# Graph attention: operand scales computed in the spectral stage, a shorter passage from gathered to dense scores, and the next block's first tile projected inside the dense phase

**Profiler page.** How to read it: one execution, slowest core, us unless ns; L and a number is a source line. 1 busy time by engine, 2 the same in 40 slices (tenths; PEclk the granted TensorE clock), 3 DMA queues, 4 the chain that set the end, 5 groups by cost and what they waited for, 6 DMA issues and landing times. The chain is left out here.

```text
span 2581.0 us, 36506 instructions
## 1 busy us (share of the span) xinstructions
PE 2101.8 (81%) x12614; PEld 1196.6 (46%) x12614; DVE 1651.1 (64%) x4961; ACT 1082.7 (42%) x1984; POOL 279.3 (11%) x292
## 2 busy tenths in 40 slices
PE   5666123288988487979896998999999999999988
PEld 3443123265634344444434775444445666544446
DVE  5666988876588797676766666664455444443347
ACT  2223001014766254545444443774444444343336
POOL 0000000000066001010101111441111000000000
PEclk9999556589999598989898999999999999999999
DMA  6000000000000000000001224000000000000003
GB/s 237 1 1 1 0 33 33 1 1 1 1 1 1 27 2 1 1 1 1 1 1 33 93 83 164 0 17 0 0 0 33 0 0 0 17 0 0 0 0 131
DMA packets 20822, 59.23 MB, mean 23 GB/s; under 512 B 3731, under 2 KB 12819, under 8 KB 16339
## 3 DMA queue, kind: packets, MB, share of 16 engines
q1 hardware_dynamic: 18582, 49.22, 5.5%
q0 software_dynamic: 2112, 8.39, 0.9%
HBM read 42.89 MB, written 14.71 MB: 22 GB/s over the span
## 5 line engine op out<-in xcount | busy, mean ns | idle before, releaser
L2220 ACT ACTIVATE gate<-ps,lstm_bias,lstm_scale 128x512 f32<-128x512 f32 (+1 forms) x504 | 353.1, 723 | 373.9 <-PE ps L2186 352.9
L2186 PE MATMUL ps<-state,wh 128*128 128x512 f16 (+1 forms) x1728 | 322.4, 346 | 0.0
L2175 PE MATMUL ps<-T,wx 128*128 x1392 | 304.4, 377 | 0.5 <-ACTq L2228 0.5
L2175 PE MATMUL ps<-T,wx_first 128*128 x1632 | 282.0, 331 | 14.3 <-ACTq L2209 9.7
L2186 PEld LDWEIGHTS ps<-state,wh 128*128 128x128 f16 x1728 | 168.9, 98 | 147.8
L2254 DVE TENSOR_TENSOR gate<-gate 128x512 f32<-128x512 f32 (+1 forms) x72 | 44.0, 611 | 293.5 <-ACT gate L2220 285.4
L2175 PEld LDWEIGHTS ps<-T,wx_first 128*128 128x128 f16 x1632 | 156.6, 96 | 136.9 <-issue 21.7
L2175 PEld LDWEIGHTS ps<-T,wx 128*128 128x128 f16 x1392 | 133.1, 96 | 168.5 <-issue 1.0
L2285 POOL COPY T<-state 128x512 f16 (+1 forms) x144 | 122.4, 914 | 791.0 <-DVE state L2269 791.0
L2267 DVE SCALAR_TENSOR_TENSOR gate<-gate 128x512 f32<-128x512 f32 (+1 forms) x144 | 102.2, 709 | 95.0 <-ACT gate L2230 95.0
L419 PE MATMUL ps<-tab,big 64*64 64x64 f32 x12 | 2.8, 338 | 152.2 <-DVE big L687 152.2
(11 more groups left out here) (498 smaller groups left out, 3803.1 us busy)
## 6 DMA issues: line engine op xcount, KB each, us to landing
split_raw<-in_l_split SPq DMA_DIRECT2D x14, 1024.0 KB, 4.8
X<-in_x POOLq DMA_DIRECT2D x4, 2048.0 KB, 23.4
x_turned<-in_x_t SPq DMA_DIRECT2D x4, 2048.0 KB, 18.5
out<-end_done SPq DMA_DIRECT2D x16, 512.0 KB, 2.9
split<-split_halves SPq DMA_DIRECT2D x6, 1024.0 KB, 4.8
wh<-split SPq DMA_DIRECT2D x3, 1024.0 KB, 4.8
wx<-split SPq DMA_DIRECT2D x2, 1024.0 KB, 6.4
l_w<-in_l_w SPq DMA_DIRECT2D x2, 512.0 KB, 10.7
```

Of the source, the lines that this page charges most:

```text
L2175: mm = pe.matmul(bank, w_x[:, a, k, col:col + P], x, start=k == 0 and a + b == 0, stop=t == 0 and k == 1 and a == 1)
L2186: mm = pe.matmul(gate_bank(c, q), w_h[:, a, k, col:col + P], state[last][:, b, k, 0:C], start=False, stop=k == 1 and a == 1)
L2220: ins = nc.scalar.activation(gate[c][q][:, 0:C], ps[:, (c * 4 + q) * 512:(c * 4 + q) * 512 + C], ACT.Tanh if q == 2 else ACT.Sigmoid, bias ...
```

**Starting point.**

| what | value |
|---|---|
| median of 3 runs | 2584.87 us (2581.81 to 2585.78) |
| the profiled execution, its own time | 2582.78 us |
| its span in the profile | 2581.0 us |
| PE busy | 2101.8 us (81%) |
| DVE busy | 1651.1 us (64%) |
| ACT busy | 1082.7 us (42%) |
| POOL busy | 279.3 us (11%) |

**Computes.**

```python
# H = x: (128, 64, 256); 4 heads of 64; src, dst: 512 edges
Xq = (H @ W_lin.T).reshape(bt, n, h, dh)
Xv = (H @ W_val.T).reshape(bt, n, h, dh)
e = einsum('behd,hd->beh', leaky_relu(Xq[:, src] + Xq[:, dst], 0.2), a)
e = e + log(A0[src, dst] + 1e-8)[None, :, None]
m = segment_max(e_t, src);  ex = exp(e_t - m[src])
attn = ex / segment_sum(ex, src)[src]
Y = segment_sum(attn[..., None] * Xv[:, dst], src)
x = layernorm(x + Y.reshape(bt, n, d) @ W_out.T)
```

**Patch.** The column norms of the attention's weights are summed and rooted in the spectral stage, beside those of the other layers, and their reciprocals are ready when the attention begins; these weights are loaded there as well. The attention's own sums of squares are gone; its weights for queries and values are loaded ahead of the edge lists, and W_out is split at the end of the first block's gather phase. In the passage the parts for the even scores are added before the last tile's scores, the division by the edge count is done while the scores are copied out of PSUM, the two fp16 parts are made straight from PSUM, the logarithms are added before the transposes, and the first dense matmuls wait for the high part alone. In the dense phase the last chunk is divided by DVE, DVE shares the copies of the last two chunks, and the turn and projection of the next block's first tile are placed there and no longer in the output phase.

```diff
+                link(ts(limits[:, 5:9], norms[:, 6:10], 2.0 ** -20, None, ALU.max))
+                link(tt(limits[:, 8:9], limits[:, 8:9], limits[:, 5:6], ALU.mult))
+                link(ts(limits[:, 8:9], limits[:, 8:9], 2 * float(D) ** 0.5, None, ALU.mult))
...
+                link(pool.tensor_copy(m.l2_limits[:, :], limits[:, 5:9]))
...
+                values += [first[k].rearrange("p k m -> p (k m)") for k in ("l2_wq", "l2_wv", "l2_wo", "l2_heads")]
...
-                        act.activation(norms[:, 6:8], found[:, 0:2], ACT.Sqrt)
+                        act.activation(norms[:, 10:12], found[:, 0:2], ACT.Sqrt)
                         act.wait_ge(over_rows_out, 2)
-                        act.activation(norms[:, 0:6], ps[:, 3584 + 2 * P:3584 + 2 * P + 6], ACT.Sqrt).then_inc(norms_out, 1)
+                        act.activation(norms[:, 0:10], ps[:, 3584 + 2 * P:3584 + 2 * P + 10], ACT.Sqrt).then_inc(norms_out, 1)
...
-                        pe.wait_ge(squares_in, 7)
+                        pe.wait_ge(squares_in, 11)
...
-        value = sb("value", [P, BT, D])
+        value = sb("value", [P, BT + 1, D])
...
+                for k in ("l2_wq_rows", "l2_heads", "l2_wq", "l2_wv"):
+                    sp.dma_start(w[k], io[k]).then_inc(projections_in, 16)
                 sp.dma_start(rows_i[:, :, :], io["edge_rows"]).then_inc(edges_in, 16)
                 sp.dma_start(w["l2_node"], io["l2_node"]).then_inc(edges_in, 16)
...
-                for k in ("l2_wq_rows", "l2_heads", "l2_wq", "l2_wv", "l2_a", "l2_wo"):
+                for k in ("l2_a", "l2_wo"):
                     sp.dma_start(w[k], io[k]).then_inc(weights_in, 16)
...
-                    for k in range(CHUNKS):
+                    for k in range(CHUNKS - 1):
...
-                pe.wait_ge(weights_in, 6 * 16)
+                pe.wait_ge(projections_in, 4 * 16)
...
-                pe.wait_ge(all_ones_in, 1)
-                pe.wait_ge(squares_in, 4)
-                for j in range(3):
-                    for c in range(2):
-                        pe.matmul(bank(3, 2)[:, j * D:(j + 1) * D], all_ones[:, :], squares[:, 2 * j + c, :],
-                                  start=c == 0, stop=c == 1)
-                for c in range(2):
-                    mm = pe.matmul(bank(2)[:, 0:HEADS], all_ones[:, :], value[:, 6, c * HEADS:(c + 1) * HEADS],
-                                   start=c == 0, stop=c == 1)
-                mm.then_inc(lengths_out, 1)
...
+                def logs(v):
                     k = v % CHUNKS
                     if k > 1:
                         pe.wait_ge(less_max, v - 1)
                     pe.matmul(bank(k % 2), ones[0:3, :], log_rows[:, k * 512:(k + 1) * 512], start=True, stop=False)
+
+                def dense(v):
+                    k = v % CHUNKS
+                    if k > 1:
+                        logs(v)
                     for j in range(2):
+                        if not k:
+                            pe.wait_ge(parts_in if j else high_in, v // CHUNKS + 1)
                         for e in range(EC):
                             mm = pe.matmul(bank(k % 2), part[j][:, e, :], pairs[:, e, k * 512:(k + 1) * 512],
                                            start=False, stop=j == 1 and e == EC - 1)
                     mm.then_inc(dense_out, 1)
...
-                    else:
-                        pe.wait_ge(odds_in, 1)
                     for t in range(BT):
                         if t + 1 < BT:
                             queries_values(first + t + 1)
+                        if q == 0 and t == 1:
+                            pe.wait_ge(odds_in, 1)
...
-                    scores(after - 1)
-
                     pe.wait_ge(even_in, q + 1)
                     for j in range(2):
                         for b in range(2):
                             rows_b = slice(b * N, (b + 1) * N)
-                            mm = pe.matmul(bank(6)[rows_b, :], even_parts[rows_b, j, :], gather[rows_b, :],
-                                           start=False, stop=j == 1)
-                    mm.then_inc(score_out, 1)
+                            pe.matmul(bank(6)[rows_b, :], even_parts[rows_b, j, :], gather[rows_b, :],
+                                      start=False, stop=False)
+                    if q == 0:
+                        pe.wait_ge(counted, 1)
+                        for e in range(EC):
+                            mm = pe.matmul(bank(7)[:, e * P:(e + 1) * P], per_edge[:, e:e + 1].broadcast_to([P, P]), eye,
+                                           start=True, stop=True)
+                        mm.then_inc(edge_row_out, 1)
+                    scores(after - 1).then_inc(score_out, 1)
+                    pe.wait_ge(v_in, after)
+                    if q == 0:
+                        pe.wait_ge(pairs_in, EC * PIECES)
+                        pe.wait_ge(log_rows_in, 16)
+                    logs(q * CHUNKS)
+                    logs(q * CHUNKS + 1)
                     pe.wait_ge(by_row_in, q + 1)
                     for e in range(EC):
                         mm = pe.transpose(bank(7)[:, e * P:(e + 1) * P], by_row[:, e * P:(e + 1) * P], eye)
                     mm.then_inc(by_edge_out, 1)
-                    pe.wait_ge(v_in, after)
-                    if q == 0:
-                        pe.wait_ge(pairs_in, EC * PIECES)
-                        pe.wait_ge(log_rows_in, 16)
-                    pe.wait_ge(parts_in, q + 1)
                     dense(q * CHUNKS)
                     dense(q * CHUNKS + 1)
                     for k in range(CHUNKS):
                         if k + 2 < CHUNKS:
                             dense(q * CHUNKS + k + 2)
+                        if q + 1 < BLOCKS and k == CHUNKS - 2:
+                            pe.wait_ge(less_max, (q + 1) * CHUNKS - 1)
+                            turn(after)
+                        if q + 1 < BLOCKS and k == CHUNKS - 1:
+                            pe.wait_ge(less_max, (q + 1) * CHUNKS)
+                            queries_values(after)
...
-                    pe.wait_ge(w_in, (q + 1) * CHUNKS * 4)
+                    pe.wait_ge(w_in, (q + 1) * KEPT)
+                    pe.wait_ge(w_rest_in, (q + 1) * 4)
...
-                            if t == LEAD:
-                                turn(after)
-                            if t == LEAD + 2:
-                                queries_values(after)
...
-                for name, _, j in column_parts:
-                    act.activation(squares[:, 2 * j:2 * j + 2, :], w[name][:, :, 0:D], ACT.Square).then_inc(squares_in, 1)
-                act.activation(value[:, 6, 0:2 * HEADS].rearrange("p (k h) -> p k h", k=2), w["l2_heads"], ACT.Square)\
-                    .then_inc(squares_in, 1)
-                keep_turned_x(0)
-                act.wait_ge(found_in, 2)
-                act.activation(lengths[:, :], lengths[:, :], ACT.Sqrt).then_inc(lengths_in, 1)
-                norm(1)
-                act.wait_ge(scales_in, 1)
-                for name, at, j in column_parts:
...
+                for name, at, j in column_parts[0:2]:
...
+                        act.wait_ge(edge_row_out, 1)
+                        act.copy(edge_row[:, :], bank(7)).then_inc(edge_row_in, 1)
                     exponential(q * CHUNKS)
                     exponential(q * CHUNKS + 1)
                     for k in range(CHUNKS):
                         if k + 2 < CHUNKS:
                             exponential(q * CHUNKS + k + 2)
-                        keep(q * CHUNKS + k)
+                        keep(q * CHUNKS + k, (0, 1) if k < CHUNKS - 2 else (0,))
+                        if q + 1 < BLOCKS:
+                            if k == 2:
+                                norm(after)
+                            if k == CHUNKS - 4:
+                                keep_turned_x(after)
+                            if k == CHUNKS - 3:
+                                keep_values(after)
...
-                            if t in (LEAD - 3, LEAD - 2):
-                                norm(after + t - LEAD + 3)
-                            if t == LEAD:
-                                keep_turned_x(after)
+                            if t == LEAD - 2:
+                                norm(after + 1)
                             if t == LEAD + 2:
                                 norm(after + 2)
-                            if t == LEAD + 3:
-                                keep_values(after)
...
+                def split_columns(name, at, j):
+                    dve.wait_ge(w_high_in, j + 1)
+                    stt(w_halves[:, 1, :, at], w[name][:, :, 0:D], scales[:, j:j + 1], w_halves[:, 0, :, at],
+                        ALU.mult, ALU.subtract).then_inc(w_in_halves, 1)
...
-                    dve.wait_ge(lengths_out, 1)
-                    total(lengths[:, 0:3], bank(3, 2)[:, 0:3 * D].rearrange("p (j n) -> p j n", j=3), AX, largest)\
-                        .then_inc(found_in, 1)
```

(143 more changed lines are left out.)

29 lines of the change are left out of this document (16 added, 13 removed).

**Estimate beforehand.** The prediction took a chain of short steps between engines, not one engine, to bound the kernel around the change. Its terms, 10.5 + 11 + 5 + 5.5 - 1.3, about 30 us, gave 2555 us, range 2547 to 2566.

**After the run.** Run time went down by 1.6%.

The changed kernel took 2543.12 us (median of 4 runs, 2540.05 to 2544.43) against 2583.34 us for the kernel before timed beside it (2580.84 to 2585.78, 4 runs). The ratio is 0.9843, 95% interval 0.9826 to 0.9860: 40 us faster. The profiled execution took 2543.57 us, its span is 2541.8 us against 2581.0 us.

What follows compares the result with a forecast made beforehand.

Steps and rivals of the forecast that it cites:

- the passage: From last scores to first dense matmul, 5.6 us: several steps leave this chain, about 2.8 us a block, 11 us in four.
- The end of the dense phase: Last eight copies shared with DVE, last division on DVE: ending some 1.2 us sooner, 5 us in four blocks.
- the next tile's step on VectorE: Turn and projection moved to where DVE is full: it gains a 0.4 us step, 1.3 us lost in three.
- The output phase: A turn and a 1.50 us projection leave a phase where PE is nearly full: 1.8 us a block, 5.5 in three.
- The start: Start of the attention: first projection near 887.5 us instead of 898.43, gather phase 10 to 11 us earlier.
- The slower TensorE named in the prediction: Start of the attention: part of the gain can go to slower PE, first projection 2.74 us against 1.50 later.
- The spectral stage: Gets four squares on ACT and a few small steps on POOL, both idle there: no cost.
- The named way to no gain: Longer POOL chain delays eigensolver's scales, or added work lowers PE's clock, over 30 us; chances 0.02 within 0.2%, 0.02 slower.

**Why the prediction was wrong.**

The main cause of the measured 40 us is a shorter chain between engines at three places of the attention: in the span, the four passages from gathered to dense scores give 18.4 us, the start 11.0 us, and the end of the dense phase with the output phases 11.3 us; all other stretches together take 1.5 us back. The largest part had a cause that was not foreseen: 6.6 of the passages' 18.4 us are TensorE's clock. The predicted time was 2555 us with a lower end of 2547; the measured 2543.12 us lies below it. The predicted terms add up to 30.7 us and the span became 39.2 us shorter; without the 6.6 us it would have been 32.6, inside the range.

The step that failed was the passage, put at "about 2.8 us a block, 11 us in four". As a sum of removed steps it was nearly right: 18.4 less the 6.6 of clock is 11.8 us, 2.5 to 2.7 in three blocks and 3.9 in the first. It was read only up to the first dense matmul, and took what follows as unchanged, a term put at nothing without a reason. In the kernel before TensorE was busy 1.8 of 5 us in the passage, and the granted clock then stood at 0.53 while the first eight dense matmuls ran (first line the timeline, second the window with the granted clock behind the engines' busy times):

```profile
1103.41 3.56 PE L1666 MATMUL ps<-pairs,part 128*128 128x512 f16 x8
1103.20:1106.60 3.40, 3.40 (x9) 1.04 (x8) 0.00 (x0) 0.00 (x0) 0.00 (x0) 0.53 0.03 5
```

They took 3.56 us, where each later chunk took 1.90. These rows lie just behind the ones the sum used. With the shorter passage the clock stays at 1.00, and VectorE gets its first chunk 1.5 to 1.8 us sooner in every block of the profile. (Two of the five profiled kernels with this passage fell partly to half clock in the first block, 0.9 us of loss.) Three runs show that the clock is the cause of this, and that the short passage keeps it up. The kernel before with idle matmuls in this wait, and not one step fewer, had its first chunk in 1.90 us in all four blocks and took 2574.26 us (ratio 0.9965); its passages became 7.1 us shorter. The Trainium skill, "TensorE: Matmul & The Clock Gate", section "What's actually happening", says that the gate follows how busy TensorE has recently been. The traces agree: 0.53 after TensorE was busy 1.8 of 5 us, and 1.00 after 4.1 of 5 us with the idle matmuls. The kernel before with the passage's changes alone had the first chunk in 1.9 us and took 2568.45 us (ratio 0.9931), so no other part of the change is needed. The changed kernel with a wait for the low part and the logarithms back lost the clock again in three blocks of four and took 2552.77 us.

The end of the dense phase was put at 5 us gained by sharing the last copies and the last division with VectorE, and 1.3 us lost by the next tile's step on VectorE: 3.7 us. The dense phases became 5.2 us shorter in all; with this part undone in the changed kernel they were 3.6 us longer. The forecast term was right; the other 1.6 us belong to the passage, which hands over the second chunk sooner (the passage's changes alone give those 1.6 us).

The output phase was put at 1.8 us a block, 5.5 us in three, for the turn and the projection that leave it. The trace shows 6.8 us in three and 0.7 us lost in the fourth. Here too the clock takes part: these phases ran partly at half clock in both kernels, and with idle matmuls ahead of them they took 23.96 us each where the changed kernel needs 25.4 to 26.5 us. With the next tile put back into the output phase they were 6.9 us longer in three blocks, and a half-clock stretch of 13.7 us returned in the second block. How much of the 6.8 us is clock and how much is work moved away, no run separates.

The start was put at 10 to 11 us and gave 11.0 us. No run undid it alone; but the start took 29.1 to 30.7 us in the three kernels without this part and 16.6 to 19.3 us in the five with it, so its price is known to some 2 us. Of the gain 2.1 us went again in the first gather phase; the other three took 56.4 us in both kernels. The slower TensorE named in the prediction is in the trace: the first two projections take 2.74 us each, and later ones 1.50. The conversion of the high part from PSUM took 0.69 us where it took 0.43 us from SBUF before, and this took back a little of each passage. The Trainium skill, "VectorE: DVE Perf Modes", section "Why PSUM operands drop a tier", states that a PSUM operand costs VectorE its faster modes; the two durations agree.

The spectral stage was to hide its added work, and no run shows a cost of it: the attention began between 875.5 and 876.8 us in the three kernels without that work and between 875.7 and 877.1 us in the five with it. The 1.1 us by which it began sooner in the profile after is within this spread. The named way to no gain, a slower clock from added work, had the clock right as a lever and its sign wrong: denser work raised it.

**What to carry to other kernels.**

When a wait between engines is shortened, read the granted clock of the stretch behind it as well: if the matmuls after the wait ran at half clock, the shorter wait can give back their time too, and here that was 6.6 us beside 11.8 us of steps. Compare the duration of the first matmuls after a wait with that of the same matmuls later in the phase; 3.56 us beside 1.90 us was the sign. Independent matmuls placed in such a wait are worth having even when nobody needs them now: idle ones alone made the kernel before about 9 us faster (7.1 us of it in the four passages), and the changed one some 10 us (8.2 us of it in the output phases).

**What the runs showed of the hardware.**

The clock fell without a long pause. In each of the last three passages of the kernel before, TensorE's waits were 0.98, 0.79 and 2.50 us with short work between them, and the clock was at half right after. With idle matmuls in the same places the waits were 0.98, 0.25 and 0.68 us, and the first chunk ran at full clock. In the changed kernel they are 0.43, 0.28 and 0.79 us, with the same outcome.

The same waits do not always give the same clock. With 0.43, 0.91 and 1.51 us (the changed kernel with the logarithms and the full wait back) the first chunk was slow in the third and fourth block and not in the second. In the first block the changed passage has waits of 1.49, 0.42 and 0.79 us: the first chunk was at full clock in three kernels that contain it, and partly at half clock in the two others (2.8 us to the first maximum instead of 1.9).

The clock of a stretch is not fixed by its own code: with the passage's changes alone, the granted clock was 0.5 for 17 us around the beginning of the first gather phase, where the profile before had 7 with the same code. With the same code the start of the attention took 16.6 us where 12.6 us of it were at half clock, and 18.5 to 19.3 us where 18.1 to 18.5 us were. The first gather phase of the changed kernels took 66.9 us in the two profiles with 3.4 us of it at half clock, and 65.3 us in the three with none. A part of the differences of one to three microseconds between profiles of these kernels comes from there, and was put down to no part of the change.
